# First group's parts placed from SBUF, heads inside a group, gates and key split on GpSimd

## The chip, the cores and the metric

One NeuronCore of a Trainium2 chip runs the whole program. The metric is device microseconds of one execution; the time before is 765.92 us, the median of 3 runs (765.19 to 767.51). Engines: TensorE (PE), VectorE (DVE), ScalarE (ACT), GpSimd (POOL) and SyncE (SP), which here only issues transfers.

## The reference, cut to what matters

The program is one transformer layer with adaptive normalisation, B = 4 batches of S = 1024 tokens of width D = 128: attention of 16 heads of 8, and after it a feed-forward layer of 8 experts with one expert a token.

```python
mod = (silu(c) @ wmod).reshape(4, 6, 1, 128)
sa, ca, ga, sb, cb, gb = mod[:, 0], ..., mod[:, 5]
ga = (2 * (ga >= 0) - 1) * maximum(abs(ga), 0.25)      # gates; gb likewise
h = layernorm(x) * (1 + ca) + sa
Q, K, V = heads(h, Wq, bq), heads(h, Wk, bk), heads(h, Wv, bv)       # [B, 16, S, 8]
scores = Q @ K.T / sqrt(8) + lam * (tanh(Q) @ J[head]) @ tanh(K).T   # causal mask
x = x + ga * (softmax(scores) @ V @ Wo.T + bo)
h = layernorm(x) * (1 + cb) + sb
expert = argmax(h @ cent.T); alpha = sigmoid(h . cent[expert])
x = x + gb * (alpha * expert_layer(h) + (1 - alpha) * h)
```

## The kernel before, in words

All instructions are written out by hand for each engine, with semaphores between engines. Attention runs batch by batch; a batch has NG = 4 groups of HG = 4 heads. For a group, `stacks` in SBUF holds 96 rows of queries (side 0) and 96 of keys (side 1) for each of its heads. A head's query is 16 rows (8 of Q, 8 of the tanh(Q) J product), its key 16 (8 of K, 8 of tanh(K)); every row is split into three bf16 parts (value, rest, rest of the rest) that a product of six TERMS puts together again, row r and term t on partition 6 r + t. So the four tensors (`TENSORS`: n = 0 is Q, 1 is tanh(K), 2 is K, 3 the J product, each [128 rows of head and channel, 1024]) are computed in T32 in float32, split into T16 (three bf16 parts) and moved across partitions into the stacks.

The move goes by HBM: `store_first` for batch 0 and `store_parts` for later ones write T16 to `q_parts` and `k_parts`, `load_term` reads a group's rows back, one transfer a term and side. In batch 0 heads 0 to 3 are stored first (tanh(K) and K by SyncE, Q and the J product by ScalarE, counted in `first_k_out`, `first_q_out`), loaded into the stacks of group 0, and then the transfer of W2 and the stores of heads 4 to 15 follow (`parts0_k`, `parts0_q`; L472 to L476). In later batches GpSimd splits (`split`), SyncE stores (L454), three parts a tensor.

Before attention a group needs the row maxima of its scores: PE multiplies chunk by chunk (L1219), DVE reduces each (L1704, L1711), PE turns the maxima (item "T"), DVE splits them, and SyncE sends them into the stacks (`send_maxima`, L442, semaphore `m_in`). For batch 0, group 0, all this and the projections stand in the list `FIRST` (X, K, Q, J, V in halves, then 22 chunks, then the first two of group 1, "T", and four more); in between PE turns the experts' weights (`turn_weights`, L1236, W1 then W2, evacuated by ScalarE at L1012, L1014). Later maxima are placed between the attention products by a planner. The attention itself is scores (L1285), exponentials on ScalarE (L1041), products with the values (L1259).

The splits of batch 0: ScalarE makes first parts (`first_q` and so on), DVE the rest (`rest0`, `last0`), ScalarE or DVE the middle part (`middle0`). The gates and the modulations of all batches are made on DVE in `conditioning` (L1441), from four banks of PSUM. Ahead of all, bias columns come from PE's transpose of 22 `rows` into `cols`, and `JL`, the block diagonal of lam times J, from one DVE operation with the mask `of_head`.

GpSimd waits for all stores of batch 0 (L675 to L678) and only then runs `fold_beta` (L681: beta folded through W1 into the bias `b1p`, 14 operations on 1024 elements or fewer); its end is `b1_ok`, for which ScalarE waits ahead of the first exponential (L1016). Every queue runs in its own order: SyncE's issues stand behind each other's waits.

Of the kernel before, what the change touches and what calls it, by code (L numbers as in the profile page):

```python
# [15 lines left out]
P = 128  # L16
# [30 lines left out]
def build(nc, x, Wq, bq, Wk, bk, Wv, bv, Wo, bo, J, lam, cent, gamma, beta, W1, b1, W2, b2, c, wmod, out):  # L47
    ctx = ExitStack()
    with ctx:
# [6 lines left out]
        def dram(name, shape, dt=F32):  # L56
# [3 lines left out]
        q_parts = dram("q_parts", [B, H, 3, ROW, S], BF16)  # L60
        k_parts = dram("k_parts", [B, H, 3, ROW, S], BF16)
# [13 lines left out]
        rows = sb("rows", [22, D])  # L75
        cols = sb("cols", [P, 22])
        gamma_c, cent_c, c_c, bq_c, bk_c = (cols[:, a:b] for a, b in ((0, 8), (8, 16), (16, 20), (20, 21), (21, 22)))
        b1c = sb("b1c", [P, E, FC])
        Jr = sb("Jr", [P, HD])
        of_head = sb("of_head", [P, H])  # L80
# [96 lines left out]
         tiles_ok, xsT_ps, xt_ok, w1_ok, h_ps, hr_ok, y_ps, ys_step, ys_ok, sp_turn, pads_out, ones_ok, route_chain, row_max, bias_ok, rows_step, x_stats, h_stats, moments_step, x_moments, h_moments, x_normed, h_scaled, act_used, lnt_ok, rows_made, act_turn, last_sums, last_adds, last_norms, silu3_ok, mb_ok, r1_ok, mid_ok, parts0_q, parts0_k, first_q_out, first_k_out, b1_in, first_ones) = [sem(n) for n in (  # L177
# [5 lines left out]
            "pads_ok w1_in w2_in w_tr w_ev w_out beta_in b1_step b1_ok w_back tiles_ok xsT_ps xt_ok w1_ok h_ps hr_ok y_ps ys_step ys_ok sp_turn pads_out ones_ok route_chain row_max bias_ok rows_step x_stats h_stats moments_step x_moments h_moments x_normed h_scaled act_used lnt_ok rows_made act_turn last_sums last_adds last_norms silu3_ok mb_ok r1_ok mid_ok parts0_q parts0_k first_q_out first_k_out b1_in first_ones").split()]  # L183
# [192 lines left out]
        POS0 = {1: 0, 2: 1, 0: 2, 3: 3}  # L376

# [21 lines left out]
        FIRST_HEADS = ((0, HG), (HG, H))  # L399

        def store_first(queue, n, heads, done):

            k, dst, off = TENSORS[n]
            h0, h1 = heads
            for j in range(3):
                queue.dma_start(dst[0, h0:h1, j, off:off + HD, :], T16[h0 * HD:h1 * HD, k, j, :]).then_inc(done, 16)

        @block.sync
        def _(sp):
# [4 lines left out]
            sp.dma_start(Jr[:, :], J.rearrange("h r c -> (h r) c")).then_inc(j_in, 16)  # L414
# [34 lines left out]
            def store_parts(b, n):  # L449
# [25 lines left out]
            for n in (0, 3):  # L475
                store_first(sp, n, FIRST_HEADS[1], parts0_q)  # L476
# [150 lines left out]
        def _(pool):  # L627
# [7 lines left out]
            g.memset(of_head[:, :], 1.0)  # L635
# [10 lines left out]
            g.affine_select(out=of_head[:, :], in_=of_head[:, :], compare_op=ALU.is_ge, fill=0.0, base=0,  # L646
                            pattern=[[-HD, H]], channel_multiplier=1)
# [8 lines left out]
            g.affine_select(out=of_head[:, :], in_=of_head[:, :], compare_op=ALU.is_ge, fill=0.0, base=HD - 1,  # L656
                            pattern=[[HD, H]], channel_multiplier=-1)
# [17 lines left out]
            pool.wait_ge(first_q_out, PARTS_OUT // 2)  # L675
            pool.wait_ge(first_k_out, PARTS_OUT // 2)
# [188 lines left out]
        def _(act):  # L865
            a = nc.scalar
            row = lambda v: v.rearrange("(a n) -> a n", a=1)
            for r0, src in ((0, gamma), (8, cent), (16, c), (20, row(bq)), (21, row(bk))):
                act.dma_start(rows[r0:r0 + src.shape[0], :], src).then_inc(rows_in, 16)
            act.dma_start(bv_b[:, :], row(bv).to_broadcast([P, D])).then_inc(bias_in, 16)  # L870
# [8 lines left out]
            a.activation(wT[:, :, :].rearrange("p n d -> p (n d)"), PS[:, 1, :], ACT.Copy).then_inc(wT_ok, 1)  # L879
# [111 lines left out]
            def middle0(n):  # L991

                k = TENSORS[n][0]
                act.wait_ge(r1_ok, POS0[n] + 1)
# [3 lines left out]
            middle0(2)  # L998
            first_j(0)
            middle0(0)  # L1000
# [870 lines left out]
```

## Time and profile before

| | |
|---|---|
| median of 3 runs | 765.92 us (765.19 to 767.51) |
| profiled execution, first to last instruction (span) | 763.0 us |
| PE busy | 676.8 us (89%) |
| DVE busy | 542.5 us (71%) |
| ACT busy | 500.7 us (66%) |
| POOL busy | 257.0 us (34%) |
| chain that ended last | PE 53%, DVE 17%, ACT 11%, DMA 6%, issue 6%, SP's queue 3% |
| share of PE in the first six of 40 slices | 3, 6, 6, 8, 8, 9 tenths |

The profile is of one execution; its own time is given as the span, and the median of the runs lies 2.9 us above it. Busy time of an engine is no measure of what it costs: what counts is which wait ends last in a stage. A slice is 19.1 us.

### The profile page before, as it was taken

The page shows a single profiled execution, that of the slowest core. Times are in us where ns is not written, and L with a number is a line of the kernel's source. Part 1 is how long each engine was busy: PE and PEld are TensorE (multiplying, and loading weights), DVE is VectorE, ACT ScalarE, POOL GpSimd, SP SyncE. Part 2 cuts the span into 40 slices and gives each one's busy share as a digit, 9 for nine tenths or more (in the row PEclk, how much of TensorE's full clock was granted, in tenths as well). Part 3 has the DMA queues.
Part 4 walks back from the last instruction along what each step waited for, and adds up shares of the span by engine and source line. Part 5 has one row for each costly group of instructions (what it writes and reads, how often), then busy time and mean ns, then how long its engine had stood idle before and what let it go on. Part 6 is the DMA issues. An engine that isn't in the chain of part 4 may idle for free.

```text
span 763.0 us, 15337 instructions
## 1 busy us (share of the span) xinstructions
PE 676.8 (89%) x5199; PEld 341.9 (45%) x5199; DVE 542.5 (71%) x1248; ACT 500.7 (66%) x1182; POOL 257.0 (34%) x340
## 2 busy tenths in 40 slices
PE   3668899999999998999999989999998989898793
PEld 2244334333333433444334434343443325888793
DVE  6969766887866787777667878778877802797553
ACT  1422577766768876667877676867576788666572
POOL 2006609200201843513129334120261300456643
PEclk9956899999999999999999999999999999999997
DMA  8377542333321250614304324326131463532510
GB/s 223 138 241 258 201 138 70 127 108 105 119 64 64 71 180 10 202 34 162 119 18 132 120 86 128 115 102 168 38 103 44 169 206 107 164 100 77 157 35 11
DMA packets 56213, 89.88 MB, mean 118 GB/s; under 512 B 11025, under 2 KB 26925, under 8 KB 55880
## 3 DMA queue, kind: packets, MB, share of 16 engines
q1 hardware_dynamic: 50484, 79.01, 33.2%
q0 software_dynamic: 3392, 7.90, 2.9%
q10 hardware_dynamic: 2260, 2.00, 0.9%
q8 instruction: 42, 0.69, 0.4%
q14 instruction: 35, 0.29, 0.1%
HBM read 50.07 MB, written 36.86 MB: 114 GB/s over the span
## 4 chain that ended last, share of the span: by engine, by line
PE 53%; DVE 17%; ACT 11%; DMA 6%; issue 6%; SPq 3%; ACTq 1%; POOL 1%; DVEq 0%; POOLq 0%
PE PS L1259 15%; PE PS L1219 12%; PE PS L1285 11%; ACT arenaA L1041 7%; DVE PS L1704 5%; PE PS L1347 3%; DVE block_max L1711 3%; PE PS L1336 3%; ACT arenaB L958 2%; PE PS L1289 2%; SPq L395 2%; DVE arenaB L1382 2%; PE PS L1224 1%; DMA arenaB<-r_den 1%; DVE arenaA L1382 1%
## 5 line engine op out<-in xcount | busy, mean ns | idle before, releaser
L1041 ACT ACTIVATE arenaA<-PS 128x512 f32<-128x512 f32 (+3 forms) x768 | 332.3, 497 | 142.8 <-PE PS L1289 97.1
L1704 DVE CUSTOM_DVE_ANT_0 PS<-PS,mask 128x1024 f32<-128x1024 f32 (+3 forms) x256 | 261.4, 1035 | 87.9 <-PE PS L1219 84.8
L1285 PE MATMUL PS<-arenaA 99*128 99x512 bf16 (+3 forms) x768 | 221.3, 332 | 14.6 <-ACT arenaA L1041 11.6
L1219 PE MATMUL PS<-arenaA 96*128 96x512 bf16 (+3 forms) x768 | 200.1, 337 | 19.8 <-DVE block_max L1711 7.9
L1285 PEld LDWEIGHTS PS<-arenaA 99*128 99x128 bf16 x768 | 71.5, 97 | 202.1 <-ACT arenaA L1041 143.1
L1259 PE MATMUL PS<-arenaA,Vs 128*9 128x512 f32 (+3 forms) x1536 | 158.3, 488 | 0.0
L1711 DVE TENSOR_REDUCE block_max<-PS 128x8 f32<-128x1024 f32 (+1 forms) x96 | 100.3, 1045 | 29.6 <-PE PS L1224 27.8
L1219 PEld LDWEIGHTS PS<-arenaA 96*128 96x128 bf16 x768 | 66.9, 100 | 84.8 <-DVE maxima L1704 28.2
L1289 PE MATMUL PS<-after,identb 128*128 128x128 bf16 x512 | 104.3, 221 | 0.0
L857 POOL DMA_INDIRECT out_dram<-arenaA x46 | 46.8, 1018 | 79.6 <-DVE arenaA L1382 76.7
L1090 ACT ACTIVATE arenaA<-PS,b1p 128x128 f32<-128x128 f32 x184 | 53.0, 375 | 26.1 <-PE PS L1336 26.0
L1336 PE MATMUL PS<-arenaA 128*128 128x128 f32 x368 | 51.4, 284 | 6.5 <-DVE arenaA L1827 6.4
L1347 PE MATMUL PS<-arenaA 128*128 x368 | 50.1, 281 | 1.8 <-issue 1.8
L1289 PEld LDWEIGHTS PS<-after,identb 128*128 128x128 bf16 x512 | 50.5, 99 | 2.3
L1224 PE MATMUL PS<-identb,after 128*128 128x128 bf16 x256 | 50.9, 227 | 0.0
L1336 PEld LDWEIGHTS PS<-arenaA 128*128 128x128 f32 x368 | 46.1, 197 | 9.8 <-DVE arenaA L1827 9.7
L800 POOL DMA_INDIRECT by_expert<-arenaB,slot x24 | 23.6, 982 | 72.1 <-PE PS L1259 72.1
L1259 PEld LDWEIGHTS PS<-arenaA,Vs 128*9 128x9 f32 x1536 | 24.6, 88 | 51.0 <-ACT arenaA L1041 27.0
L1347 PEld LDWEIGHTS PS<-arenaA 128*128 128x128 f32 x368 | 45.9, 196 | 2.3 <-issue 2.3
L669 POOL TENSOR_TENSOR arenaB<-arenaB 128x1024 f32<-128x1024 f32 x12 | 25.6, 2136 | 55.6 <-ACT arenaB L899 55.6
L1704 DVE DVE_READ_ACCUMULATOR2_ANT maxima<- 128x1 f32 x256 | 35.5, 138 | 0.2
L1827 DVE COPY arenaA<-PS 128x128 f32<-128x128 f32 x46 | 12.9, 282 | 29.4 <-PE PS L1327 29.3
(220 smaller groups left out, 686.9 us busy)
## 6 DMA issues: line engine op xcount, KB each, us to landing
arenaA<-k_parts SPq DMA_DIRECT2D x96, 128.0 KB, 2.7
arenaA<-q_parts SPq DMA_DIRECT2D x93, 128.0 KB, 2.6
o_raw<-OT SPq DMA_DIRECT2D x32, 256.0 KB, 2.0
arenaA<-by_expert SPq DMA_DIRECT2D x31, 192.5 KB, 3.1
q_parts<-arenaB SPq DMA_DIRECT2D x18, 256.0 KB, 3.4
k_parts<-arenaB SPq DMA_DIRECT2D x18, 256.0 KB, 4.3
arenaA<-in_L_ffn_W_dram SPq DMA_DIRECT2D x2, 2048.0 KB, 10.7
w_turned<-arenaA SPq DMA_DIRECT2D x2, 2048.0 KB, 6.9
```

The lines of the kernel that those rows point to most:

```text
L857: g.indirect_dma_start(out_rows, bass.IndirectOffsetOnAxis(ap=XSI[n % NX][:, TOKEN:GATE], axis=0), YS[:, n % U, :], None, bounds_check=B * ...
L1041: a.activation(PT[:, u % EB, h, off:HALF], PS[:, 4 + n % SB_, off:HALF], ACT.Exp).then_inc(exp_ok, 1)
L1090: last = a.activation(HR[:, n % 3, k * P:(k + 1) * P], PS[:, 3 + n % 2, k * P:(k + 1) * P], ACT.Relu, bias=b1p[:, bass.ds(expert[n] * FC + ...
L1219: last = mm(PS[:, place + c0 // HALF, at:at + c1 - c0], SQ(g, h)[0:KROWS, t * P:(t + 1) * P], SK(g, h)[0:KROWS, c0:c1], start=(at == 0), s ...
L1224: last = mm(diag, after[:, :], identb[:, :], start=False, stop=True, skip_group_check=True)
L1259: last = mm(PS[32 * h:32 * h + VW, 7, off:HALF], Vs[:, g, (kb * HG + h) * VW:(kb * HG + h + 1) * VW], PT[:, u % EB, h, off:HALF], start=(k ...
L1285: last = mm(bank[:, off:HALF], SK(g, h)[0:MROWS, kb * P:(kb + 1) * P], SQ(g, h)[0:MROWS, qc * HALF + off:(qc + 1) * HALF], start=True, sto ...
L1289: last = mm(bank[:, off:off + P], identb[:, :], after[:, :], start=False, stop=True, skip_group_check=True)
L1336: last = mm(PS[:, 3 + n % 2, k * P:(k + 1) * P], W1C[n % 3][:, k * P:(k + 1) * P], XT[:, n % 3, :], start=(k == 0), stop=True, skip_group_ ...
L1347: last = mm(PS[:, 6 + n % 2, 0:D], HR[:, n % 3, k * P:(k + 1) * P], W2T[:, bass.ds(expert[n] * FF + k * P, P)], start=(k == 0), stop=(k == ...
L1704: v.tensor_tensor_reduce(out=src, in0=src, in1=mask[:, S - n:S], scale=1.0, scalar=-3e38, op0=ALU.add, op1=ALU.max, accum_out=maxima[:, pl ...
L1711: v.tensor_reduce(block_max[:, place % 2, heads[0]:heads[-1] + 1, t, 0:t + 1], src.rearrange("p h (c q) -> p h c q", q=P), AX.X, ALU.max). ...
```

## The change

Heads move inside a group: rows of Q and K are ordered (group, channel, head) instead of (head, channel), by permuted evacuations of the turned weights and a permuted `JL`; `q_parts` and `k_parts` become [B, NG, 3, ROW, HG, S]. So the first 32 partitions of T16 are group 0, and they are copied from SBUF to SBUF straight into the stacks, part by part as each is ready (`place_first`, 21 transfers on SyncE and 3 on ScalarE); heads 4 to 15 are stored to HBM, groups outermost. The split of the first K moves from DVE to GpSimd, and so do the gates; the modulations' evacuation moves from DVE to ScalarE. The biases of Q and K get two rows of their own, a permuting copy on ScalarE and a PE transpose of their own; J comes in four transfers on ScalarE's queue instead of one on SyncE's. PE turns 2 instead of 6 weight blocks ahead of the maxima.

```diff
-        q_parts = dram("q_parts", [B, H, 3, ROW, S], BF16)
+        q_parts = dram("q_parts", [B, NG, 3, ROW, HG, S], BF16)          # k_parts likewise
...
             queue.dma_start(stacks[t:KROWS:TERMS, g, side, :, :],
-                            (q_parts, k_parts)[side][bass.ds(b, 1), g * HG:(g + 1) * HG, PART_OF[side][t], :, :].rearrange("a h r q -> (a r) h q"))\
+                            (q_parts, k_parts)[side][bass.ds(b, 1), g, PART_OF[side][t], :, :, :].rearrange("a r h q -> (a r) h q"))\
                 .then_inc(stack_in[g], 16)
...
-        def store_first(queue, n, heads, done):
+        def store_first(queue, n, done):
             k, dst, off = TENSORS[n]
-            h0, h1 = heads
             for j in range(3):
-                queue.dma_start(dst[0, h0:h1, j, off:off + HD, :], T16[h0 * HD:h1 * HD, k, j, :]).then_inc(done, 16)
+                queue.dma_start(dst[0, 1:NG, j, off:off + HD, :, :].rearrange("g r h q -> g (r h) q"), T16[HG * HD:H * HD, k, j, :]).then_inc(done, 16)
+
+        def place_first(queue, n, j):
+            k, dst, off = TENSORS[n]
+            side = int(dst is k_parts)
+            for t in range(TERMS):
+                if PART_OF[side][t] == j:
+                    rows_ = stacks[off * TERMS + t:(off + HD - 1) * TERMS + t + 1:TERMS, 0, side, :, :]
+                    queue.dma_start(rows_, T16[0:HG * HD, k, j, :]).then_inc(stack_in[0], 16)
...
                 for j in range(3):
-                    sp.dma_start(dst[bass.ds(b, 1), :, j, off:off + HD, :].rearrange("a h r q -> (a h) r q"),
+                    sp.dma_start(dst[bass.ds(b, 1), :, j, off:off + HD, :, :].rearrange("a g r h q -> (a g) (r h) q"),
                                  T16[:, k, j, :]).then_inc(parts_out, 16)
...
+            sp.wait_ge(first_ok, 1)
+            place_first(sp, 1, 0)
+            sp.wait_ge(first_ok, 2)
+            place_first(sp, 2, 0)
+            sp.wait_ge(split0_step, 1)
+            place_first(sp, 1, 1)
+            sp.wait_ge(split0_ok, 1)
+            place_first(sp, 1, 2)
+            sp.wait_ge(first_ok, 3)
+            place_first(sp, 0, 0)
+            sp.wait_ge(key_step, 2)
+            place_first(sp, 2, 1)
+            sp.wait_ge(key_step, 3)
+            place_first(sp, 2, 2)
+            sp.wait_ge(first_ok, 4)
+            place_first(sp, 3, 0)
+            sp.wait_ge(mid_ok, 1)
+            place_first(sp, 0, 1)
+            sp.wait_ge(split0_ok, 2)
+            place_first(sp, 0, 2)
             for n in (1, 2):
-                sp.wait_ge(split0_ok, POS0[n] + 1)
-                store_first(sp, n, FIRST_HEADS[0], first_k_out)
-            sp.wait_ge(first_k_out, PARTS_OUT // 2)
-            load_side(0, 0, 1)
-            sp.wait_ge(first_q_out, PARTS_OUT // 2)
-            for t in (0, 2, 4):
-                load_term(sp, 0, 0, 0, t)
+                store_first(sp, n, parts0_k)
             sp.dma_start(Aap[:, 20480:24576].rearrange("p (e f) -> p e f", e=E), W2.rearrange("e d n -> d e n")).then_inc(w2_in, 16)
-            for n in (1, 2):
-                store_first(sp, n, FIRST_HEADS[1], parts0_k)
             for n in (0, 3):
-                store_first(sp, n, FIRST_HEADS[1], parts0_q)
+                sp.wait_ge(split0_ok, DVE_POS0[n] + 1)
+                store_first(sp, n, parts0_q)
...
+            def split_first_keys():                                       # on GpSimd
+                pool.wait_ge(first_ok, 2)
+                a = T32[:, 1, :]
+                g.tensor_tensor(a, a, T16[:, 1, 0, :], ALU.subtract).then_inc(key_step, 1)
+                pool.wait_ge(key_step, 1)
+                g.tensor_tensor(T16[:, 1, 1, :], a, zero[:, 0:1].to_broadcast([P, S]), ALU.add).then_inc(key_step, 1)
+                pool.wait_ge(key_step, 2)
+                g.tensor_tensor(T16[:, 1, 2, :], a, T16[:, 1, 1, :], ALU.subtract).then_inc(key_step, 1)
+            split_first_keys()
+            def conditioning():                                           # on GpSimd, 13 operations of 512 elements
...
+            conditioning()
+            pool.wait_ge(stack_in[0], FIRST_STACK)
             pool.wait_ge(parts0_q, PARTS_OUT // 2)
             pool.wait_ge(parts0_k, PARTS_OUT // 2)
             pool.sem_inc(stored, 1)
...
+            for gr in range(NG):
+                act.dma_start(Jr[gr * HG * HD:(gr + 1) * HG * HD, :], J[gr * HG:(gr + 1) * HG, :, :].rearrange("h r c -> r h c")).then_inc(j_in, 16)
+            act.wait_ge(bqk_in, 2 * 16)
+            a.activation(brow[:, 1, :].rearrange("p (g c h) -> p g c h", g=NG, h=HG),
+                         brow[:, 0, :].rearrange("p (g h c) -> p g c h", g=NG, h=HG), ACT.Copy).then_inc(brow_ok, 1)
...
-            middle0(2)
-            first_j(0)
             middle0(0)
+            first_j(0)
             middle0(3)
-            for n in (0, 3):
-                act.wait_ge(split0_ok, POS0[n] + 1)
-                store_first(act, n, FIRST_HEADS[0], first_q_out)
-            act.wait_ge(first_q_out, PARTS_OUT // 2)
-            for t in (1, 3, 5):
-                load_term(act, 0, 0, 0, t)
+            act.wait_ge(mid_ok, 2)
+            place_first(act, 3, 1)
+            act.wait_ge(split0_ok, 3)
+            place_first(act, 3, 2)
+            act.wait_ge(mod_ps, 2)
+            a.activation(MB[:, :, :, :].rearrange("p b k d -> p b (k d)"), PS[:, 4:8, :], ACT.Copy).then_inc(mb_ok, 1)
...
-                for _ in range(6 if i == len(PREP) - 1 else ...):
+                for _ in range(2 if i == len(PREP) - 1 else ...):
                     turn_weights(turned_weights)
...
             first_item(0)
             first_item(1)
+            dve.wait_ge(j_in, NG * 16)
+            dve.wait_ge(consts_ok, 1)
+            dve.wait_ge(bias_in, 4 * 16)
+            link(v.tensor_reduce(of_place[:, :], ident[:, :].rearrange("p (a h) -> p h a", h=HG), AX.X, ALU.add))
+            link(v.scalar_tensor_tensor(Jh, ...))
+            tt(JL, ...)                                                  # was one operation ahead of first_item(0)
             batch_stats(1)
...
             rest0(1)
             middle0(1)
             last0(1)
-            rest0(2)
+            rest0(0)
             first_item(6)
             first_item(7)
-            last0(2)
-            rest0(0)
+            last0(0)
             rest0(3)
-            last0(0)
             last0(3)
             first_item(8)
             first_item(9)
-            conditioning()
             for i in range(len(PREP), len(FIRST)):
                 first_item(i)
+            dve.wait_ge(mod_ok, 1)
```

## Rows read from the trace of the kernel before

**Rows 1.** The chain that ended last, 0 to 110 us: start, us, what.

```profile
38.09 5.37 DMA q_parts<-arenaB
```

**Rows 2.** Waits of 0 to 110 us: waiter, releaser, us in total, times, longest.

```profile
POOL arenaA L690 <- DMA q_parts<-arenaB: 57.8, 1, 57.8
...
ACT arenaA L1041 <- POOL b1p L701: 8.4, 1, 8.4
```

**Rows 3.** Timeline of GpSimd, 0 to 120 us: start, us, engine, line, operation.

```profile
63.59 9.29 POOL L690 TENSOR_TENSOR arenaA<-arenaA,OT 128x1024 f32<-128x1024 f32 x4 [57.77 <-DMA q_parts<-arenaB]
...
83.46 0.26 POOL L701 TENSOR_TENSOR b1p<-arenaA,b1c 128x32 f32<-128x32 f32 x1
```

**Rows 4.** Timeline of SyncE's queue, 0 to 120 us.

```profile
45.35 0.59 SPq L472 DMA_DIRECT2D arenaA<-in_L_ffn_W_dram  x1
...
45.98 4.82 SPq L406 DMA_DIRECT2D k_parts<-arenaB  x6
...
63.23 3.83 SPq L395 DMA_DIRECT2D arenaA<-q_parts  x6
```

**Rows 5.** Timeline of ScalarE and its queue, 0 to 120 us.

```profile
7.19 1.28 ACT L877 ACT_TABLE_LOAD   x1 [7.19 <-issue]
...
22.56 1.04 ACT L909 ACTIVATE arenaB<-arenaB 128x1024 bf16<-128x1024 f32 x1
...
34.78 3.91 ACTq L406 DMA_DIRECT2D q_parts<-arenaB  x6
...
83.75 1.08 ACT L1041 ACTIVATE arenaA<-PS 128x512 f32<-128x512 f32 x2 [8.35 <-POOL b1p L701]
```

**Rows 6.** Windows: from:to, us, busy of PE, PEld, DVE, ACT, POOL, PEclk, DMA share, GB/s.

```profile
41.00:42.00 1.00, 1.00 (x7) 1.00 (x5) 0.97 (x3) 0.00 (x0) 0.00 (x0) 0.50 0.27 102
...
61.00:62.00 1.00, 1.00 (x4) 0.25 (x2) 1.00 (x2) 0.00 (x0) 0.00 (x0) 0.50 0.77 294
...
134.00:135.00 1.00, 1.00 (x9) 0.41 (x6) 0.45 (x2) 0.41 (x1) 0.92 (x2) 1.00 1.00 350
```

**Rows 7.** Timeline of VectorE, 0 to 60 us.

```profile
17.89 0.75 DVE L1479 TENSOR_SCALAR arenaB<-PS,cols 128x512 f32<-128x512 f32 x1 [0.50 <-PE PS L1156]
...
23.25 0.74 DVE L1477 TENSOR_SCALAR arenaB<-PS,bqs 128x512 f32<-128x512 f32 x1
...
24.14 1.23 DVE L1382 TENSOR_TENSOR arenaB<-arenaB 128x1024 f32<-128x1024 f32 x1
```

**Rows 8.** Timelines of GpSimd and VectorE around 275 us.

```profile
273.37 2.13 POOL L674 TENSOR_TENSOR arenaB<-arenaB 128x1024 bf16<-128x1024 f32 x1
...
274.92 1.67 DVE L1382 TENSOR_TENSOR arenaB<-arenaB 128x1024 f32<-128x1024 f32 x1
```

**Rows 9.** GpSimd's groups by shape: xcount | busy us, mean ns.

```profile
L669 POOL TENSOR_TENSOR arenaB<-arenaB 128x1024 f32<-128x1024 f32 x12 | 25.6, 2136 | 55.6 <-ACT arenaB L899 55.6
...
L672 POOL TENSOR_TENSOR arenaB<-arenaB,zero 128x1024 bf16<-128x1024 f32 x12 | 22.7, 1894 | 0.9
...
L698 POOL TENSOR_TENSOR arenaA<-arenaA 128x512 f32<-128x512 f32 x1 | 1.3, 1252 | 0.1
```

**Rows 10.** DMA issues of 30 to 60 us: xcount, KB each, us to landing.

```profile
Vs<-arenaB SPq DMA_DIRECT2D x1, 144.0 KB, 7.8
```

**Rows 11.** Timeline of SyncE's queue, 105 to 360 us.

```profile
131.34 3.96 SPq L454 DMA_DIRECT2D k_parts<-arenaB  x6
...
151.19 0.76 SPq L442 DMA_DIRECT2D arenaA<-mrow  x1
...
269.93 4.91 SPq L454 DMA_DIRECT2D k_parts<-arenaB  x6
...
292.48 0.78 SPq L442 DMA_DIRECT2D arenaA<-mrow  x1
```

**Rows 12.** Timeline of TensorE, first scores of group 2 in batches 0 and 1.

```profile
155.67 0.39 PE L1285 MATMUL PS<-arenaA 99*128 99x512 bf16 x1
...
296.32 0.39 PE L1285 MATMUL PS<-arenaA 99*128 99x512 bf16 x1
```

More of the change, by code:

```diff
@@ L74, in build @@
         wT = sb("wT", [P, 4, D])
-        rows = sb("rows", [22, D])
-        cols = sb("cols", [P, 22])
-        gamma_c, cent_c, c_c, bq_c, bk_c = (cols[:, a:b] for a, b in ((0, 8), (8, 16), (16, 20), (20, 21), (21, 22)))
+        rows = sb("rows", [20, D])
+        cols = sb("cols", [P, 20])
+        gamma_c, cent_c, c_c = (cols[:, a:b] for a, b in ((0, 8), (8, 16), (16, 20)))
+        brow = sb("brow", [2, 2, D])
+        bqk = sb("bqk", [P, 2])
+        bq_c, bk_c = bqk[:, 0:1], bqk[:, 1:2]
         b1c = sb("b1c", [P, E, FC])
         Jr = sb("Jr", [P, HD])
-        of_head = sb("of_head", [P, H])
+        of_group = sb("of_group", [P, NG])
+        of_place = sb("of_place", [P, HG])
+        Jh = sb("Jh", [P, HD * HG])
         JL = sb("JL", [P, P])
@@ L674, in split, with then @@
                 g.tensor_tensor(T16[:, k, 2, :], a, T16[:, k, 1, :], ALU.subtract).then_inc(done_sem, 1)
-            pool.wait_ge(first_q_out, PARTS_OUT // 2)
-            pool.wait_ge(first_k_out, PARTS_OUT // 2)
+            def split_first_keys():
[8 more added lines that the diff above has]
+            def conditioning():
+                done = [0]
+                def then(ins):
+                    done[0] += 1
+                    ins.then_inc(gate_step, 1)
+                    pool.wait_ge(gate_step, done[0])
+                pool.wait_ge(mb_ok, 1)
+                pool.wait_ge(wT_ok, 1)
+                pool.wait_ge(bias_in, 4 * 16)
+                g.tensor_scalar(base[:, :], iota_e, float(PHASES[0][2]), 0.0, ALU.mult, ALU.add)
+                g.tensor_scalar(MB[:, :, 2, :], MB[:, :, 2, :], 1.0, 0.0, ALU.add, ALU.add)
+                for k in (0, 3):
+                    gate, sign, size = MB[:, :, k, :], ga_bo[:, :, :], WOG[:, :, :]
+                    then(g.tensor_scalar(sign, gate, 0.0, 2.0, ALU.is_ge, ALU.mult))
+                    then(g.tensor_scalar(sign, sign, 1.0, 0.0, ALU.subtract, ALU.add))
+                    then(g.tensor_tensor(size, gate, sign, ALU.mult))
+                    then(g.tensor_scalar(size, size, 0.25, 0.0, ALU.max, ALU.add))
+                    then(g.tensor_tensor(gate, size, sign, ALU.mult))
+                g.tensor_tensor(WOG[:, :, :], MB[:, :, 0, :], wT[:, 3:4, :].to_broadcast([P, B, D]), ALU.mult)
+                g.tensor_tensor(ga_bo[:, :, :], MB[:, :, 0, :], bo_b[:, :].unsqueeze(1).to_broadcast([P, B, D]), ALU.mult).then_inc(mod_ok, 1)
+            conditioning()
+            pool.wait_ge(stack_in[0], FIRST_STACK)
             pool.wait_ge(parts0_q, PARTS_OUT // 2)
@@ L878, in _ @@
             act.wait_ge(wT_ps, 1)
-            a.activation(wT[:, :, :].rearrange("p n d -> p (n d)"), PS[:, 1, :], ACT.Copy).then_inc(wT_ok, 1)
+            for n in range(2):
+                a.activation(wT[:, n, :].rearrange("p (g c h) -> p g c h", g=NG, h=HG),
+                             PS[:, 1, n * P:(n + 1) * P].rearrange("p (g h c) -> p g c h", g=NG, h=HG), ACT.Copy)
+            a.activation(wT[:, 2:4, :].rearrange("p n d -> p (n d)"), PS[:, 1, 2 * P:4 * P], ACT.Copy).then_inc(wT_ok, 1)
             act.wait_ge(modT_ok, 1)
@@ L1112, in _ @@
             pe.wait_ge(consts_ok, 1)
-            pe.wait_ge(rows_in, 5 * 16)
-            t_.transpose(PS[:, 0, 0:22], rows[:, :], ident[0:22, 0:22]).then_inc(cols_ps, 1)
+            pe.wait_ge(rows_in, 3 * 16)
+            t_.transpose(PS[:, 0, 0:20], rows[:, :], ident[0:20, 0:20]).then_inc(cols_ps, 1)
+            pe.wait_ge(brow_ok, 1)
+            t_.transpose(PS[:, 3, 0:2], brow[:, 1, :], ident[0:2, 0:2]).then_inc(bqk_ps, 1)
             pe.wait_ge(w_in, 5 * 16)
@@ L1243, in _ @@
                     modulations()
-                for _ in range(6 if i == len(PREP) - 1 else 1 if i >= len(PREP) + (0 if turned_weights < 8 else W2_FROM) and turned_weights < 16 else 0):
+                for _ in range(2 if i == len(PREP) - 1 else 1 if i >= len(PREP) + (0 if turned_weights < 8 else W2_FROM) and turned_weights < 16 else 0):
                     turn_weights(turned_weights)
```

68 lines of the change are left out of this document (29 added, 39 removed).

## The prediction, made before the result was known

> **What bounds the kernel now.** The page's slices come first: TensorE is busy 90% or more in most of them and far below only in the first three (3, 6 and 6 tenths, 0 to 57 us), and those are slices that the change rewrites. So I read the chain that ended last over 0 to 110 us, the waits of that stretch, and then the timelines of the queues.
>
> The chain shows why the first maxima of group 0 start late: the query parts are stored to HBM and loaded back, and the last step of that is a store landing for 5.37 us after its issue [rows 1]. That detour is what the change replaces. But the attention does not start when the maxima are done. In the waits, ScalarE's first exponential waits 8.4 us for `b1p` on GpSimd, and GpSimd waits 57.8 us for the stores of the other twelve heads [rows 2]. `fold_beta` starts at 63.59, 0.36 after SyncE's own wait for the same stores ends at 63.23 [rows 3, 4], and ends at 83.46 + 0.26 = 83.72; the exponentials begin at 83.75 [rows 5]. So what sets the start of the attention is: landing of the first batch's remaining stores, plus 0.36, plus 20.13 us of `fold_beta`. The changed kernel keeps this chain: `fold_beta` still follows the waits for `parts0_q` and `parts0_k`, ScalarE still waits for `b1_ok`. A gain in front of the maxima is worth only as much as these stores land sooner. I therefore priced the stores.
>
> **What the new layout does to the stores.** The windows show the DMA share of three kinds of stores. Alone on the queues at 41 to 42 us are the 64 KB stores of four heads: share 0.27 at 102 GB/s. At 61 to 62 the stores of twelve heads: 0.77 at 294. At 134 to 135 the stores of all sixteen: 1.00 at 350 [rows 6]. The share is the outermost count of the target, heads, over 16 (0.25, 0.75, 1.00): a store runs on as many engines as its outermost dimension counts, each at 21.9 to 25.5 GB/s (350/16, 102/4; I take 23.5). Stores in flight together do not spread to other engines, or six of them would show more than 0.27.
> The new layout puts groups outermost: `g r h q -> g (r h) q` has an outermost count of 3 in `store_first`, and `a g r h q -> (a g) (r h) q` a count of 4 in `store_parts`, where before it was 12 and 16. By the rows that is 3 and 4 engines. The rows alone leave open whether a longer contiguous run, 64 KB instead of 16, would be dealt out to more engines (rival 2).
> On that the Trainium skill speaks against the change (DMA: Bandwidth & Descriptors, "Why a DMA increments its semaphore by 16 and not by 1"): a DMA takes the largest number up to 16 that divides the slowest dimension of both sides, whatever the length of the runs, so 3 and 4 here, and the lowest-numbered engines. The trace agrees at 4, 12 and 16; by the rule the sum is 794 as below; without it the 763 of rival 2 would stay open.
>
> **The sum, part by part, against the profiled execution's span of 763.0 us.**
> (a) Preparation. ScalarE issues four J transfers and a copy of the biases before its first exponential; the table load now at 7.19 [rows 5] comes some 1.5 us later, of which VectorE's own chain hides about 1. Two bias copies and the three-step build of `JL` (0.75 us as four small VectorE operations of about 0.2) add to VectorE, which then waits for the J transfers behind the `beta` transfer. VectorE has 0.50 us of slack ahead of its first key evacuation [rows 7]. I take +1.6 us; bounds +0.7 (all hidden) and +5 (issues behind a full queue, a second table load of 1.28). The last query evacuation, 23.25 + 0.74 [rows 7], then ends at 25.6.
> (b) Key split on GpSimd, 2.13 + 1.89 + 2.13 = 6.15 us a tensor [rows 8, 9]. It starts when ScalarE has the key's first part, 22.56 + 1.04 + 1.6 = 25.2 [rows 5], just when VectorE starts its own splits. Does it cost VectorE time? A 128x1024 addition takes VectorE 1.23 us alone [rows 7]; at 274.92, with GpSimd in a split until 273.37 + 2.13 = 275.50, it takes 1.67 and ends 1.09 after GpSimd [rows 8]: it waited. Read as taking turns by whole operations, that makes the two alternate here, and VectorE's first split, 3.2 us of it, ends at 34.5 and not 28.9. Bounds 0 and 6.15; I take 5.4, nearest to the row at 274.92. The Trainium skill (SBUF — State Buffer, "SBUF: two separate sides") states such a lock on the ports that VectorE and GpSimd share, held for a whole instruction, when VectorE has two SBUF inputs; the trace agrees with 0.44 us of waiting. By the rule the sum is the one below, and if the 0.44 had another cause 5 us less. VectorE is rid of one tensor (2 x 1.2), which stood behind other work anyway: ScalarE's part copies are late next.
> (c) Placing. SyncE issues 21 transfers, ScalarE 3, at 0.65 each (six in 3.91 [rows 5]), each as its part is ready. Walking the order of the code with (a) and (b): the last key part at 34.5, then 13 issues with the J part at 38.1 among them; SyncE is done at 42.8. The stacks stand at about 45, then ScalarE's copy of the modulations, two weight turns, first maxima near 46. Before, the store of the other heads began at 45.98 [rows 4], so SyncE is 3.2 us earlier. Shared outermost count 8: 8 KB an engine, hidden by the issues.
> (d) Stores of heads 4 to 15. 192 KB over 3 engines is 64 KB each; twelve make 768 KB. W2 lies between them in the same queue with 2048/16 = 128 KB. That these queue up is visible: the `Vs` transfer issued behind the query stores landed after 7.8 us [rows 10]. 917,504 bytes at 23.5 GB/s are 39.0 us (36.0 to 41.9). With 1.4 us for the first issue (4.82/6 = 0.80 [rows 4]) and the landing, an estimate, the last lands at 42.8 + 40.4 = 83.2, not 63.23. W2 itself is there near 66 (384 + 128 KB at that rate); the weight turns that wait for it hold the later maxima up by a few us, all before 99.
> (e) Gates on GpSimd: 13 operations of 512 elements at 0.6 to 1.25 (the addition of that size takes 1.25 [rows 9], half of it where one operand is a constant is the low bound), 8 to 17 us from 46: done by 63, hidden under (d). On VectorE they lay under the store and load of the parts [rows 1] and were hidden, so their removal brings nothing. `fold_beta` runs from 83.6 to 103.7, the exponentials start at 103.7: +20.0 us. The maxima of group 0 have ended by then. Group 1's parts are loaded from 83.2 on: 12 issues at 0.64 (six in 3.83 [rows 4]), 2.6 to land by the page, some 5 for the chunks, the transpose and the sending, so TensorE can begin near 99; the loads of groups 2 and 3 behind it shift by some 17. All lie inside the 20.
> (f) Later batches. After 131.34 nine stores are issued [rows 11]; on 4 engines each holds 64 KB of one engine, 25.1 us together, so the engines are busy until 131.34 + 0.8 + 25.1 = 157.2. The row maxima of group 2 are sent at 151.19, on the same queue, three rows and so three engines; if every transfer starts at the same first engine, as the six stores that did not spread suggest, they stand behind the stores. With the output half ahead of them (0.7) and 1 us to land they arrive at 158.9; TensorE wants them at 155.67 [rows 12]: 3.2 us late. The two middle batches repeat it, from 269.93 with a 512 KB load ahead (1.4): 298.9 against 296.32, 2.6 us each. Sum 8.4; bounds 0 (25.5 GB/s and faster landing) and 16 (21.9 GB/s and two more us a time).
> (g) The loads of later groups become one run of 8 KB a partition; an issue stays about 0.6, no gain taken.
> Sum: +20.0 + 8.4 = +28.4, span 791.4. The median before, 765.92, lies 2.9 above the span; 765.92 + 28.4 = **794 us**.
>
> **Rivals.**
> 1. Stores narrow, later batches not hit (the queue drains before the maxima are sent, or the wait falls into slack): only (a) to (e), 765.9 + 20.0 = 786. For: the stall hangs on 3 us of 25. Against: the `Vs` transfer that waited in line [rows 10].
> 2. Faster: the DMA spreads a contiguous run of 64 KB over more engines than its outermost count. It decides at 12 engines: then the last store lands as far after its issue as now, 3.2 us earlier with SyncE, and everything follows: 763. Without the exclusion of (b), 5 us more: 758. For: the new target has longer runs. Against: the old targets were contiguous within a head too, 16 KB, and still showed 0.27 and 0.77.
> 3. GpSimd's gates set the end: if stores are quick and the gates take 17 us, `fold_beta` starts at 63 as now: no change, 766.
> 4. The splits on GpSimd and VectorE do not take turns (the 1.67 [rows 8] has another cause): 794 - 5 = 789, inside the forecast.
>
> **How the numbers follow.** Forecast 0.66 (own range 778 to 808: (b) at 0, (d) at 36.0 and (f) at 3 on the low side; (d) at 41.9, (f) at 16 and (a) at 5 on the high one); rival 1 0.17; rival 2 0.11, most of it faster; rival 3 0.06. Slower by over 0.3% (2.3 us, about what a measurement of this kernel can tell from no change): 0.83. Within 0.3%: 0.07. Faster: 0.10. The range 776 to 809 takes in the forecast and rival 1 and leaves out the other two.
>
> **What would show it.** In the changed kernel's windows the stores of heads 4 to 15 should show a DMA share near 0.19 at some 70 GB/s once W2's other engines are done, `fold_beta` should start near 84 and the first exponential near 104; first maxima near 46; VectorE's additions from 25 to 34 should alternate with GpSimd's; TensorE should wait for the row maxima of group 2 in three batches. A share of 0.75 in the stores makes the prediction wrong; a start of the exponentials under 84 us gives rival 2, one near 104 without later waits rival 1.

## The result: 802.6 us, 37 slower than before

The changed kernel takes 802.55 us (median of 6 runs, 800.71 to 806.95) against 765.42 for the kernel before (6 runs, 763.56 to 767.51). The ratio is 1.0486, 95% interval 1.0466 to 1.0507. The profiled span grew from 763.0 to 800.0 us. The prediction was 794 with a range of 776 to 809.

### Where the 37 us are

The first exponential starts at 106.68 and not at 83.75 [rows 5]: 22.9 us. The other 14.1 us, net of about 1 us gained elsewhere, are lost later, in three of the four batches. I read the first part from the queues and engines of the first 110 us. The timeline of SyncE's queue, changed kernel (start us, us, engine, line, operation):

```profile
27.32 18.90 SPq L420 DMA_DIRECT2D arenaA<-arenaB  x21
46.27 8.51 SPq L409 DMA_DIRECT2D k_parts<-arenaB  x6
54.83 2.42 SPq L502 DMA_DIRECT2D arenaA<-in_L_ffn_W_dram  x1
57.30 18.31 SPq L409 DMA_DIRECT2D q_parts<-arenaB  x6
...
86.43 3.75 SPq L401 DMA_DIRECT2D arenaA<-q_parts  x6
```

The 21 placing transfers end at 46.22. The stores of the other twelve heads follow at once, and the load of group 1, which waits for all of them, is issued at 86.43: 40.2 us later. Before, the same distance was 63.23 - 45.98 = 17.3 us [rows 4]. The windows of that stretch say why (busy of PE, PEld, DVE, ACT, POOL, then PEclk, DMA share, GB/s):

```profile
48.00:52.00 4.00, 4.00 (x24) 3.60 (x23) 1.44 (x3) 2.06 (x3) 3.92 (x3) 0.50 0.20 52
70.00:75.00 5.00, 4.03 (x16) 3.14 (x17) 1.65 (x3) 1.19 (x2) 0.00 (x0) 0.50 0.20 77
```

0.20 of the 16 engines at 77 GB/s, and at 52 in the first microseconds: three engines, where the stores of twelve heads used to run at 0.77 and 294 [rows 6]. GpSimd and ScalarE then wait in series (timelines of both, changed kernel):

```profile
47.44 1.95 POOL L726 TENSOR_SCALAR MB<-MB 128x512 f32<-128x512 f32 x1
...
68.08 1.26 POOL L736 TENSOR_TENSOR ga_bo<-MB,bo_b 128x512 f32<-128x512 f32 x1
86.59 9.23 POOL L752 TENSOR_TENSOR arenaA<-arenaA,OT 128x1024 f32<-128x1024 f32 x4 [17.25 <-issue]
...
106.38 0.26 POOL L763 TENSOR_TENSOR b1p<-arenaA,b1c 128x32 f32<-128x32 f32 x1
```
```profile
106.68 1.08 ACT L1112 ACTIVATE arenaA<-PS 128x512 f32<-128x512 f32 x2 [25.10 <-POOL b1p L763]
```

The gates end at 69.34; GpSimd then idles 17.25 us for the stores (the row ends in "issue" where the one of before named the stores; the end of the wait falls 0.2 us after SyncE's own for the same stores), runs `fold_beta` from 86.59 to 106.6, and ScalarE has waited 25.1 us for it. This is the chain of [rows 2, 3], 23 us later.

The rest sits at group 2 of the first three batches. The waits of 230 to 380 us, the middle one of the three:

```profile
PE PS L1358 <- DMA arenaA<-mrow: 3.1, 1, 3.1
```

and the windows and TensorE's timeline around it:

```profile
320.00:326.00 6.00, 3.41 (x34) 1.28 (x26) 4.03 (x7) 0.91 (x5) 0.00 (x0) 0.98 0.26 100
326.00:332.00 6.00, 4.87 (x23) 1.93 (x24) 0.89 (x2) 4.09 (x9) 0.00 (x0) 0.50 0.02 4
332.00:336.00 4.00, 3.50 (x30) 1.76 (x28) 3.62 (x6) 3.18 (x9) 0.56 (x1) 0.93 0.00 0
```
```profile
327.13 0.61 PE L1358 MATMUL PS<-arenaA 99*128 99x512 bf16 x1 [3.06 <-DMA arenaA<-mrow]
```

Stores on four engines (0.26, 100 GB/s) are still under way when the row maxima are sent, and TensorE stands still for 3.06 us. What I had not priced is in the second window. The clock fell while TensorE stood still (0.89 from 325 to 326 us), and it is 0.50, the 1.2 GHz level, from 326 to 332, of which 4.9 us lie behind the wait; from 332 to 336 it averages 0.93.

### The profile page after: what moved, and what is told of

It is laid out like the page before. It is cut to its first block, busy times and chain, and to the rows that moved or that the text cites. A ratio compares the mean times of both kernels' runs of the same rounds, so it can differ in the third digit from the quotient of the medians.

```text
span 800.0 us, 15350 instructions
## 1 busy us (share of the span) xinstructions
PE 682.1 (85%) x5200; PEld 344.0 (43%) x5200; DVE 538.1 (67%) x1236; ACT 503.6 (63%) x1185; POOL 284.7 (36%) x357
## 4 chain that ended last, share of the span: by engine, by line
PE 54%; DVE 15%; ACT 11%; issue 8%; SPq 4%; POOL 4%; DMA 3%; ACTq 1%; DVEq 0%; POOLq 0%
PE PS L1332 14%; PE PS L1358 12%; PE PS L1292 11%; ACT arenaA L1112 7%; DVE PS L1761 5%; PE PS L1409 4%; PE PS L1420 4%; DMA arenaA<-mrow 3%; SPq L409 3%; DVE block_max L1768 2%; PE PS L1362 2%; ACT arenaB L1030 2%; PE PS L1297 1%; POOL arenaA L760 1%; POOL arenaA L752 1%
## 5 line engine op out<-in xcount | busy, mean ns | idle before, releaser
L1358 PE MATMUL PS<-arenaA 99*128 99x512 bf16 (+3 forms) x768 | 224.8, 337 | 24.8 <-ACT arenaA L1112 12.3
L1362 PE MATMUL PS<-after,identb 128*128 128x128 bf16 x512 | 105.9, 224 | 0.0
L698 POOL TENSOR_TENSOR arenaB<-arenaB 128x1024 f32<-128x1024 f32 x12 | 25.6, 2134 | 55.6 <-ACT arenaB L971 55.6
```

Source lines behind the costliest of these rows:

```text
L1358: last = mm(bank[:, off:HALF], SK(g, h)[0:MROWS, kb * P:(kb + 1) * P], SQ(g, h)[0:MROWS, qc * HALF + off:(qc + 1) * HALF], start=True, sto ...
L1362: last = mm(bank[:, off:off + P], identb[:, :], after[:, :], start=False, stop=True, skip_group_check=True)
```

## The experiments

All times are medians, compared with runs of the kernel before on the same chip. Those medians of before lie between 764.8 and 766.0, so a difference between two rows of the table can be off by some 1 us. "Start" is the first exponential of the profiled execution.

| kernel | time us | ratio to before, 95% | start us | waits for row maxima of group 2, us |
|---|---|---|---|---|
| before | 765.4 | | 83.75 | none |
| changed | 802.55 | 1.0486 [1.0466, 1.0507] | 106.68 | 9.6 in three |
| x_spread | 770.97 | 1.0070 [1.0048, 1.0093] | 89.57 | none |
| x_first | 784.33 | 1.0245 [1.0221, 1.0268] | 89.25 | 9.5 |
| x_later | 787.34 | 1.0296 [1.0268, 1.0324] | 106.79 | none |
| x_sfold | 775.41 | 1.0143 [1.0115, 1.0171] | 83.33 | none |
| x_sfold2 | 763.23 | 0.9980 [0.9968, 0.9993] | 82.64 | none |
| x_oneop | 766.85 (one run) | | 87.18 | none |
| x_keydve | 796.99 | 1.0431 [1.0405, 1.0458] | 102.54 | 8.4 |
| x_jsync | 800.03 | 1.0454 [1.0428, 1.0481] | 102.32 | 11.8 |
| x_fold2 | 798.80 | 1.0430 [1.0403, 1.0456] | 103.61 | 9.6 |
| b_fold | 764.97 | 0.9995 [0.9984, 1.0006] | 81.09 | none |
| x_best | 754.19 | 0.9860 [0.9836, 0.9884] | 74.31 | none |
| x_best_t | 754.66 | 0.9857 [0.9838, 0.9876] | 75.17 | none |

### Is it the stores' width, and is it one loss or two?

x_spread changes only the order of the dimensions in HBM, so that the store's outermost count becomes 24 (first batch) and 32:

```diff
-q_parts = dram("q_parts", [B, NG, 3, ROW, HG, S], BF16)
+q_parts = dram("q_parts", [B, 3, NG, HD, 2, HG, S], BF16)
-dst[0, 1:NG, j, off:off + HD, :, :].rearrange("g r h q -> g (r h) q")
+dst[0, j, 1:NG, :, off // HD, :, :].rearrange("g c h q -> (g c) h q")
-dst[bass.ds(b, 1), :, j, off:off + HD, :, :].rearrange("a g r h q -> (a g) (r h) q")
+dst[bass.ds(b, 1), j, :, :, off // HD, :, :].rearrange("a g c h q -> (a g c) h q")
```

(k_parts, the load and the placed rows follow the same order.) x_first uses this layout for the first batch alone, x_later for the other three alone.

> Changed kernel, only the order of the dimensions of the two tensors in HBM differs: the part index moves ahead of the groups, so that (group, row, place) run as one outermost count (32 in a later batch's store, 24 in the first's), with as many bytes and transfers. Theory (the stores' outermost count sets the engines): DMA share 0.7 or more while the first stores run, they land 17 us after 46.3, near 64; GpSimd's gates (47.2 to 69.3) now end last, fold_beta runs from 69.4 to 89.3, first exponential 89.5 (106.7 in the changed kernel, 83.75 before); no wait of TensorE for the row maxima of group 2. Span 769, time 771 (767 to 776). Rival A, the width is not the cause (long landing comes from the many transfers on the queue): time within 3 us of 802. Rival B, the gates on GpSimd bind nothing: first exponential at 84, time 766.

> Spread layout for the first batch alone, later batches narrow as in the changed kernel. Theory (two separate losses): first exponential near 89.5 as with both spread, three waits of 3.1 to 3.4 us for the row maxima remain; the 14.1 us of the later batches stay: span 783, time 785 (781 to 790). Rival A, all the loss is one (the late first stage alone, the waits follow from it): 771. Rival B (the loss sits in the later batches): over 795.

> Spread layout for batches 1 to 3 alone, first batch narrow as in the changed kernel. Theory: first exponential stays at 106.7; the three waits for the row maxima go, and with them what follows from them (9.6 us of waits, 4.5 us more of the 14.1 beside them): span 786, time 788 (785 to 793). Rival A, the 4.5 us beside the waits have another cause (the new row order, the loads): 793. Rival B, the waits do not depend on the stores' width: 802.

Measured: 770.97, 784.33 and 787.34, against 771, 785 and 788 expected. Of x_spread a window and GpSimd's timeline:

```profile
60.00:65.00 5.00, 4.36 (x20) 2.16 (x18) 4.36 (x8) 0.00 (x0) 4.75 (x4) 0.50 0.73 278
```
```profile
69.44 9.28 POOL L753 TENSOR_TENSOR arenaA<-arenaA,OT 128x1024 f32<-128x1024 f32 x4
...
89.28 0.26 POOL L764 TENSOR_TENSOR b1p<-arenaA,b1c 128x32 f32<-128x32 f32 x1
```

With as many bytes and transfers the share is 0.73 at 278 GB/s, near the 0.77 and 294 of before [rows 6], and not 0.20. The stores are no longer what ends last: `fold_beta` follows the gates at 69.44 without a gap. That is the prediction's rival 3, real once the stores are quick, and it is worth 89.57 - 83.75 = 5.8 us. x_first and x_later show two separate losses: with the first batch spread the start is 89.25 and the three waits stay; with the later ones spread the waits go and the start stays.

x_later also sizes one wait. Against it, the changed kernel's sends of the row maxima and stores of the output run 0.6 us ahead before the first wait, then behind by 4.4, 9.0 and 13.8 us after the three: 5.0, 4.6 and 4.8 us each, for waits of 3.4, 3.1 and 3.1. So about 1.6 us a time is not waiting. TensorE runs the same matmuls in the same order in both kernels here, so one can follow by how much each lags behind its twin in x_later. Behind the middle wait, x_later has:

```profile
319.58 0.39 PE L1363 MATMUL PS<-arenaA 99*128 99x512 bf16 x1
...
323.39 0.22 PE L1367 MATMUL PS<-after,identb 128*128 128x128 bf16 x1
```

The changed kernel does the first of these at 327.13 (in 0.61 us) and the last at 332.46. The lag is 4.42 us ahead of the wait, 7.55 on the first matmul behind it and 9.07 on the last, and there it stays (it touches 9.76 just before, until x_later in its turn waits 0.72 us for ScalarE). In x_later the same stretch shows no slow clock:

```profile
321.00:327.00 6.00, 4.72 (x44) 2.08 (x42) 4.70 (x8) 6.00 (x16) 0.62 (x1) 1.00 0.00 0
```

44 matmuls in six microseconds at clock 1.00, where the changed kernel did 23 at 0.50. So the 1.5 us here that are not waiting fall into the stretch at the slow clock. It is the same at the other two waits: the lag grows by a further 1.5 and 1.6 us while the clock is low, and no further behind it. No run held the clock up while the wait stayed. The spans of the two kernels differ by 15.2 us; the last 1.5 appear behind the last row maxima and were not followed.

### What was late next: the order on GpSimd

x_sfold is x_spread with `fold_beta` ahead of the gates and the waits for the stores; the waits for the gates' result move to the second batch.

```diff
-conditioning()
-pool.wait_ge(stack_in[0], FIRST_STACK)
-pool.wait_ge(parts0_q, PARTS_OUT // 2)
-pool.wait_ge(parts0_k, PARTS_OUT // 2)
-pool.sem_inc(stored, 1)
 fold_beta()
+conditioning()
+...
+pool.sem_inc(stored, 1)
```

> Spread layout everywhere, and fold_beta on GpSimd ahead of the gates and of the waits for the stores; the waits for the gates move to the second batch. Theory: fold_beta starts when the first eight weight turns are evacuated, near 57, and ends near 77; the gates run from 77 to 99 and nobody waits; first exponential is set by the sending of the first row maxima, 82 to 84; span 762, time 764 (760 to 769). Rival A, with fold_beta beside VectorE's maxima and the gates beside the first batch, GpSimd slows VectorE: 768 to 772. Rival B, the order on GpSimd does not matter once the stores are spread: as x_spread.

775.41: the start came at 83.33 as expected, and yet the kernel lost 4.4 us against x_spread. The waits show the price of my own order:

```profile
ACT arenaB L1001 <- POOLq L764: 11.8, 1, 11.8
```

ScalarE's next work between the exponentials is the next batch's normalization, which waits for `stored`, and GpSimd gave `stored` only behind 22 us of gates. In-order ScalarE held the exponentials behind it. x_sfold2 puts the waits and `stored` between `fold_beta` and the gates, nothing else:

> As the spread kernel with fold_beta first, but the waits for the stores and the increment of `stored` now stand between fold_beta and the gates. In the run before ScalarE's first normalization of the next batch waited 11.8 us for `stored`, which GpSimd gave only behind the gates. Theory: that wait was the whole loss; first exponential at 83.3 again, no gap behind it: span 773.5 - 11.0 = 762.5, time 764.5 (762 to 768). Rival A, the gates beside the first batch slow VectorE and the splits: 768 to 772. Rival B, the order on GpSimd loses elsewhere: 775 as before.

763.23, and the 11.8 us are gone. That settles it: same work, one semaphore earlier, 11 to 12 us (12.2 between the medians, 11.0 when each is set against the kernel before on its chip).

x_fold2 makes the same edit to the changed kernel with its narrow stores, to see what else they hold up.

> Changed kernel with its narrow stores, fold_beta first on GpSimd (then the waits for the stores, `stored`, the gates). Asks what the narrow stores hold up besides fold_beta. Theory: fold_beta runs 57 to 77, but the first row maxima of group 0 are sent behind the loads of group 1, which wait for the same stores (99.67 in the changed kernel), so the first exponential comes at 102.7 instead of 106.7; the waits in the later batches stay: span 796, time 798.5 (796 to 801). Rival, fold_beta is the only thing that waits for the stores: first exponential at 83, time 779.

798.80, start 103.61. `fold_beta` ran from 57.01 to 77.1, GpSimd's wait for the stores then ended at 86.71 (its row names the stores), and the start moved by only 3.1 us: the first row maxima are sent behind group 1's loads, and these wait for the same stores. Two paths ran in parallel from the narrow stores to the start, 3 us apart; taking one away gives 3 us.

### The terms of the preparation

x_keydve takes the first batch's key split off GpSimd:

```diff
-            split_first_keys()
...
-            middle0(0)
+            middle0(2)
             first_j(0)
+            middle0(0)
             middle0(3)
...
-            rest0(0)
+            rest0(2)
             first_item(6)
             first_item(7)
-            last0(0)
+            last0(2)
+            rest0(0)
             rest0(3)
+            last0(0)
             last0(3)
```

(What SyncE and ScalarE wait for follows the new order.)

> Changed kernel with its narrow stores, key split of the first batch back on VectorE and ScalarE (one copy) in the order of the kernel before. Theory (GpSimd and VectorE hold each other up: VectorE's first addition took 2.81 us, the cast 2.27, against 1.23 and 0.69): these take 1.23 and 0.69 again, the last query part is ready near 40.5 and not 44.3, SyncE ends the placing near 42.7 and not 46.2, and since the narrow stores gate the attention all of it counts: first exponential 103.2, span 796.5, time 799 (797 to 801). Rival, the long operations have another cause or SyncE's issues set the pace anyway: 802.5 within 1.

The end of the preparation and VectorE's first split in the changed kernel, and the split in x_keydve:

```profile
27.90 0.74 DVE L1534 TENSOR_SCALAR arenaB<-PS,bqs 128x512 f32<-128x512 f32 x1
28.79 2.81 DVE L1455 TENSOR_TENSOR arenaB<-arenaB 128x1024 f32<-128x1024 f32 x1
31.64 2.27 DVE L1795 CAST arenaB<-arenaB 128x1024 bf16<-128x1024 f32 x1
34.01 4.09 DVE L1455 TENSOR_TENSOR arenaB<-arenaB 128x1024 bf16<-128x1024 f32 x2
```
```profile
28.51 1.23 DVE L1455 TENSOR_TENSOR arenaB<-arenaB 128x1024 f32<-128x1024 f32 x1
29.77 0.69 DVE L1795 CAST arenaB<-arenaB 128x1024 bf16<-128x1024 f32 x1
30.57 2.36 DVE L1455 TENSOR_TENSOR arenaB<-arenaB 128x1024 bf16<-128x1024 f32 x2
```

These four operations (three of the first split, one of the next) take 9.2 us beside GpSimd and 4.3 alone. GpSimd's side in the changed kernel shows the turns:

```profile
28.40 2.13 POOL L708 TENSOR_TENSOR arenaB<-arenaB 128x1024 f32<-128x1024 f32 x1 [22.59 <-ACT arenaB L981]
30.60 2.75 POOL L710 TENSOR_TENSOR arenaB<-arenaB,zero 128x1024 bf16<-128x1024 f32 x1
33.43 2.45 POOL L712 TENSOR_TENSOR arenaB<-arenaB 128x1024 bf16<-128x1024 f32 x1
```

VectorE's first addition begins at 28.79, GpSimd's ends at 30.53, and VectorE's ends 1.07 after that; GpSimd's second operation begins at 30.60, takes 2.75 where alone it takes 1.89 [rows 9], and ends 0.56 before VectorE's cast. The Trainium skill (SBUF — State Buffer, "SBUF: two separate sides") describes this as an exclusive hold on a shared port pair for a whole instruction; the trace agrees. The start came 4.1 us earlier; the time fell by 5.6 (5.0 when each is set against the kernel before on its chip). The three waits were also 1.2 us shorter in the profiled execution.

x_jsync moves the four issues of J from ScalarE to SyncE:

```diff
             sp.dma_start(wm[:, :], wmod).then_inc(w_in, 16)
+            for gr in range(NG):
+                sp.dma_start(Jr[gr * HG * HD:(gr + 1) * HG * HD, :], J[gr * HG:(gr + 1) * HG, :, :].rearrange("h r c -> r h c")).then_inc(j_in, 16)
...
-            for gr in range(NG):
-                act.dma_start(Jr[gr * HG * HD:(gr + 1) * HG * HD, :], J[gr * HG:(gr + 1) * HG, :, :].rearrange("h r c -> r h c")).then_inc(j_in, 16)
```

> Changed kernel, only the four transfers of J issued by SyncE behind the modulation weights instead of by ScalarE ahead of its table load. Theory: the 4.65 us by which the preparation came later are ScalarE's queue: with 2.96 us of J issues gone the table load starts at 9.3, everything from the first projection to the placing is 3.0 us earlier, and the narrow stores hand it through: first exponential 103.7, span 797, time 799.5 (798 to 801). Rival, VectorE's new operations (biases, the three steps for JL) are the delay: 802.

ScalarE's table load in the changed kernel and in x_jsync:

```profile
12.21 1.28 ACT L943 ACT_TABLE_LOAD   x1 [12.21 <-issue]
```
```profile
6.73 1.28 ACT L943 ACT_TABLE_LOAD   x1 [6.73 <-issue]
```

It is 5.5 us earlier, more than the 2.96 that the J issues took: the issues of `b1c` and `beta` ahead of them shrank too, from 1.60 to 0.74 and from 3.02 to 1.39 us. Why an issue gets shorter when later ones leave the queue I can't say from these traces. The start came 4.36 us earlier, nearly the whole 4.65, so the bias copies and the three steps for `JL` cost next to nothing (the last query evacuation begins at 23.61, before at 23.25). The time fell by only 2.5; in the profiled execution the three waits for the row maxima took 11.8 us instead of 9.6, which fits. How long these waits are changes from kernel to kernel (8.4 to 11.8) and I have no rule for it.

x_oneop is x_spread with the second, empty arithmetic step of five of the gates' operations removed (`1.0, 0.0, ALU.add, ALU.add` becomes `1.0, None, ALU.add`, and so on).

> Spread kernel, five of the gates' operations on GpSimd with one arithmetic step and no second one (add 1, subtract 1, maximum with 0.25), the two with a comparison and a product as before. In the spread kernel the gates set fold_beta. If the 1.93 us of a TENSOR_SCALAR are its two steps, the five fall to about 1.0 and the first exponential comes at 84.9, time 766.3; if one TENSOR_SCALAR costs 1.93 whatever its steps, nothing moves: 89.5, time 771.

Neither case: each of the five took about 1.50 us instead of 1.93, start 87.18, 766.85 us.

```profile
47.32 1.52 POOL L727 TENSOR_SCALAR MB<-MB 128x512 f32<-128x512 f32 x1
```

### A version that beats both, and what the copying is worth

x_best joins the four edits: spread layout, `fold_beta` first with `stored` ahead of the gates, the key split off GpSimd, J on SyncE. b_fold is the kernel before with `fold_beta` first and nothing else.

> Four edits to the changed kernel together: spread layout, fold_beta first and the gates behind `stored`, key split back on VectorE and ScalarE, J issued by SyncE. Theory: what the last two gave in the narrow kernels (4.1 and 4.4 us at the first exponential) comes on top of the spread kernel with fold_beta first, since there the row maxima set the start: 82.64 - 8.5 = 74.1, span 751.6, time 754.5 (752 to 758). Rival, another floor holds the start (landing of W2, of the stores or of group 1's parts): first exponential at 78 or later, 758 or more.

> The kernel before, with one edit alone: fold_beta on GpSimd ahead of its waits for the stores. Asks how much of the 11 us of the four edits together needs the copying from SBUF to SBUF. Theory: without the copying the first row maxima are sent at 79.68 and land near 82.2, 1.3 us ahead of the old start at 83.75: first exponential 82.5, time 764.0 (763 to 766), within 0.3% of before. Rival, fold_beta was the bound by much more: first exponential near 75, time 757.

x_best takes 754.19 us, 1.4% less than before, with the first exponential at 74.31:

```profile
74.31 1.09 ACT L1112 ACTIVATE arenaA<-PS 128x512 f32<-128x512 f32 x2 [10.49 <-PE PS L1362]
```

b_fold is no different from before (0.9995). Its profiled execution starts the exponentials at 81.09, 2.7 us earlier, of which the medians show 0.8; that execution was the fastest of eleven, and where the rest goes in the others is open. There `fold_beta` ended at 72.8, and ScalarE then waited 8.3 us for TensorE's scores, whose row maxima were sent at 77.10. So in the kernel before a second bound stands close behind the old gate, the row maxima and the store and load of the parts ahead of them, and the change moves that one: VectorE's first maxima begin at 41.99 in x_best and at 50.33 before. What the change does to the first batch (the copying, the gates off VectorE, two weight turns ahead of the maxima instead of six) is worth some 11 us in the medians once the stores are spread, `fold_beta` does not wait, and GpSimd and ScalarE's queue don't delay the parts. The starts of x_best and b_fold lie 6.8 us apart; the rest was not followed, and no run takes the three parts of the change from each other. Set against x_sfold2 (763.23), the narrow stores alone (x_fold2) or the order on GpSimd alone (x_spread, x_sfold) turn the change into a loss.

x_best_t is x_best with group 0's row maxima turned before group 1's first chunks:

```diff
-                [("m", 1, 0), ("m", 1, 1), ("T", 0, 0)] + [("m", 1, k) for k in range(2, EARLY)]
+                [("T", 0, 0), ("m", 1, 0), ("m", 1, 1)] + [("m", 1, k) for k in range(2, EARLY)]
```

> The four edits, and the turning of group 0's row maxima moved ahead of group 1's first two chunks in the order of the first maxima. In the run of the four edits VectorE had group 0's maxima at 65.51, then waited 2.15 us for a chunk of group 1 (TensorE 3.09 us for its loads) and sent the rows at 70.32. Theory: sent near 67.3, landing before 70, first exponential near 71.5 and the whole 2.8 earlier: time 751.5 (750 to 753.5). Rival, fold_beta's end at 67.8, the W2 turns or TensorE's order take over and hold the start at 73 or later: 753 to 754.

No gain: 754.66. Group 0's maxima were complete 1.9 us later than in x_best (67.41 against 65.51), the rows were sent at 69.36 and not 70.32, but the first scores stand behind group 1's chunks in TensorE's own order, and the start was 75.17. The rival held.

## Why the prediction was right, and where its steps missed

- **(d), the stores' width, carries the result and held.** Predicted 40.4 us from the first issue to the last landing, measured 40.2; share 0.20 at 77 GB/s against 0.19 at some 70. That the sums meet within 0.2 us is partly luck: 77 GB/s over three engines is 25.7 each, just above the bounds of 21.9 to 25.5, and at that rate the 917,504 bytes take 35.7 us and not 39.0. The stores began slower (52 GB/s from 48 to 52 us); the rest of the difference was not followed. W2, priced to be there near 66, kept TensorE waiting until 70.97, inside the wait for the stores. The Trainium skill's rule that it was weighed against (DMA: Bandwidth & Descriptors, "Why a DMA increments its semaphore by 16 and not by 1") gives three engines for an outermost count of 3 and four for 4, whatever the length of the runs. The trace agrees: stores of four show 0.27 at 102 with runs of 16 KB [rows 6] and 0.26 at 100 with runs of 64 KB. Rival 2 is out.
- **(a), the preparation, was mis-sized.** I took +1.6 with an upper bound of 5; it was 27.90 - 23.25 = 4.65 [rows 7]. I put the table load 1.5 us later and let VectorE's chain hide one of them. It came 5.0 us later, since ScalarE's queue spent 7.6 us on three groups of issues (`b1c` 1.60, `beta` 3.02, J 2.96), and VectorE waited 4.5 us for the exponential behind it. The bound named "issues behind a full queue" was the right row to lean towards.
- **(b), the turn-taking, held.** 5.4 predicted; VectorE's four operations took 4.9 us longer, and taking the split off GpSimd moved the start by 4.1. Rival 4 is out.
- **(c), the placing,** ended at 46.2 and not 42.8. That is (a)'s 3.0 us, less 0.5 of (b), and 0.9 of its own. (The 34.5 written there for the end of the first split is 34.2 by its own terms, 25.6 + 3.2 + 5.4.)
- **(e), the gates, were mis-sized and hidden.** 22.2 us, not 8 to 17: I had priced the operations with a constant below the addition (0.6 to 1.25), and they take 1.93. Under the narrow stores it cost nothing. Once these are spread it costs 5.8.
- **The start** was predicted +20.0 and came at +22.9; the 2.9 are (a).
- **(f), the later batches, had the right place and too small a price.** Waits of 3.2, 2.6 and 2.6 were predicted and 3.4, 3.1 and 3.1 came, in the three batches and at group 2; rival 1 is out. But I counted a wait of TensorE at its own length. It cost 4.6 to 5.0 us each time. Predicted 8.4, measured 14.1 net of what the later batches gained (about 1 us in x_later).
- The sum was 28.4 and the time rose by 37.0. The missing 8.6 are 2.9 of (a) and 5.7 of (f). That the result still lies in the range is in part luck: (f)'s high side of 16 allowed for slower engines and a later landing; some 4.6 us of what came is slow time behind the three waits, which has no term there. (The low end of the own range adds up to 780, not 778: 794 - 5.4 - 3.0 - 5.4.)

## What to carry to other kernels

Before changing a layout in HBM, read the outermost count of every store on both sides and the DMA share it will leave: the layout that makes loads one long run may leave the stores three engines of sixteen. When a detour is removed, follow the gate that sets the end back through every in-order queue; in x_sfold it was a semaphore given by GpSimd behind work that nobody needed yet, and 11 to 12 us hung on its place. Price a stall of TensorE with what follows it, not at its own length.

## What the runs showed of the hardware that I had not expected

- On GpSimd a TENSOR_SCALAR of 128x512 takes 1.93 us with two arithmetic steps and about 1.50 with one, more than a TENSOR_TENSOR of that size with two inputs (1.26).
- VectorE's cast, with a single input, was held up by GpSimd as the additions were: 2.27 against 0.69 us. The Trainium skill (SBUF — State Buffer, "SBUF: two separate sides") names VectorE's operations in a 2-port mode beside those with two SBUF inputs; the trace agrees on the hold, and no row shows which mode the cast ran in.
- After the middle wait of 3.1 us TensorE worked at the 1.2 GHz level (0.50) for some 5 us, as the windows of 320 to 336 us show, and lost 1.5 us more by it than the wait itself.
